# First expert layer computed transposed, with its weights loaded per tile from HBM into a ring

## The chip, the cores and the metric

One core of one Trainium2 chip runs the whole program. The metric is the device time of one execution in microseconds (us), and the kernel before is given as the median of three executions. In the profile PE is TensorE's matmul, PEld its weight load (which overlaps PE), DVE is VectorE, ACT ScalarE, POOL GpSimd and SP SyncE. A q behind an engine's name is its instruction queue, which issues DMAs.

## What is computed

The reference is a graph layer (two graph convolutions on 6250 nodes with 256 features, each with relu and batch norm) and then a mixture of experts. Only the second part is touched:

```python
x = x + gnn(layernorm(x))
x = x + ffn(layernorm(x))
# ffn, with 16 experts, top 2, H = 256, F = 512, float32:
gate_logits = x @ gate_w + gate_b
topk_vals, topk_idx = top_k(gate_logits, 2)
topk_w = softmax(topk_vals)
h = relu(einsum('bsh,ehf->bsef', x, w1) + b1)
expert_out = einsum('bsef,efh->bseh', h, w2) + b2
moe = sum(topk_w[..., None] * take_along_axis(expert_out, topk_idx), axis=2)
out = layernorm(x + moe) * gamma + beta
```

## The kernel before

The program runs stage after stage, and each engine's instructions stand in a fixed order that is written out by hand, with semaphores between the engines. The graph stages come first (to about 1565 us). Then come four stages of the mixture of experts:

- `gate_stage` (L1177, about 1567 to 1690 us) takes two tiles of 128 nodes at a time, 25 batches in all. ScalarE applies the batch norm (`zn`, L1263), TensorE transposes it back (`z_back_ps`, L1305), VectorE adds x and makes the layer norm, TensorE transposes the normalized rows (`xn_t_ps`, L1330) and multiplies them by the gate's weights (`gate_ps`, L1320). ScalarE's queue also issues two loads (L1285) that bring the first weights of all 16 experts, 8 MB, into a resident tile `ew1`, 64 KB in each partition. They stand in its order after the second `normalize`.
- `route_stage` (L1397, to about 1766 us) ranks the tokens and gives each of 114 expert tiles (MT, 128 slots each) one expert (`m.expert`). It also loads three of four slices of the second weights, `ew2`.
- `expert_stage` (L1644, about 1766 to 2256 us) is the stage of the change. A tile of 128 token rows is gathered by POOL (L1678) from `token_rows` into one of two buffers `xe`. TensorE transposes it (L1700), ScalarE copies it to `xeT` (L1741). TensorE then multiplies `xeT` as the stationary operand with 512 columns of `ew1` (L1717, chosen by the expert's number in a register), ScalarE copies the result to `hid` (L1754), TensorE transposes `hid` in four pieces into `hidT_ps` (L1707), and VectorE adds the bias column and applies relu into `hidT` (L1772). Layer 2 (L1729) multiplies `hidT` with `ew2`, VectorE scales and adds it to the bias (`ye`, L1765), and POOL adds it to `moe_sums` by an indirect DMA (L1688).
- `combine_stage` (to the end) adds the two experts' parts and makes the last layer norm.

In the expert stage the engines are a software pipeline. TensorE's loop, in iteration t, transposes `xe` of tile t, transposes `hid` of tile t-2, does layer 1 of tile t-1 and layer 2 of tile t-2. VectorE's loop, in iteration t, does `ye` of tile t-3, `hidT` of tile t-2 and `token_weight` of tile t (L1779), in this order. POOL's loop gathers tile t+1 and then adds tile t-3. A gather of tile t+2 waits until TensorE has transposed tile t and VectorE has read its weight column, since both read the same `xe` buffer:

```python
def gather(t):
    wait(pool, s_xt, t - XE + 1)
    wait(pool, s_ws, t - XE + 1)
    pool.indirect_dma_start(out=xe[t % XE][:], ...)
```

SP's part of the stage is one load: it waits for the gather of tile 1 and loads the last slice of `ew2`, 2 MB (L1669). ScalarE's queue loads the 2 MB of broadcast bias rows at the start (L1735).

Of the kernel before, what the change touches and what calls it, by code (L numbers as in the profile page):

```python
# [23 lines left out]
F32 = mybir.dt.float32  # L24
# [9 lines left out]
P = 128  # L34
N = 6250
D = 256
# [1139 lines left out]

def gate_stage(nc, m, x, gate_w, gate_b, beta, ew1):  # L1177
    RING = 3
    with ExitStack() as ctx:
# [28 lines left out]
        with nc.Block() as block:  # L1208
# [48 lines left out]
            def _(act):  # L1257
# [132 lines left out]
def route_stage(nc, m, eb1, ew2):  # L1390
# [7 lines left out]
    with ExitStack() as ctx:  # L1398
# [51 lines left out]
        with nc.Block() as block:  # L1450
            @block.sync
            def _(sp):
                sp.dma_start(m.acc[0:NPAD, :], m.rows[0:NPAD, 0:D]).then_inc(s_init, 16)
                sp.dma_start(rows1[:], eb1.rearrange("e (c p) -> (e c) p", p=P)).then_inc(s_b1, 16)
                for k in range(3):
                    sp.dma_start(m.ew2[k][:], ew2[:, k * P:(k + 1) * P, :].rearrange("e p f -> p e f")).then_inc(m.s_weights2, 16)
                sp.wait_ge(s_extra, 2)
                sp.dma_start(m.rows[:, D:RW].rearrange("(t p) d -> p t d", p=P), extras[:]).then_inc(s_exin, 16)
                sp.wait_ge(s_exin, 16)
                sp.wait_ge(s_init, 16)  # L1460
                sp.wait_ge(m.s_weights, 32)

# [180 lines left out]

def expert_stage(nc, m, ew2, eb2):  # L1644
    XE, YE = 2, 3
    with ExitStack() as ctx:
# [12 lines left out]
        xps, hps, tps, yps = ps("xe_ps"), ps("hid_ps"), ps("hidT_ps"), ps("ye_ps")  # L1659
        s_in, s_sum = [sem(f"xe_in{i}") for i in range(XE)], [sem(f"ye_summed{i}") for i in range(YE)]  # L1660
        s_xt, s_xc, s_h, s_hid, s_ht, s_hc, s_y, s_yb, s_yc, s_ws, s_w2, s_b2 = (sem(n) for n in (
            "xe_transposed", "xeT_copied", "hid_ready", "hid_copied", "hid_transposed", "hidT_copied", "ye_ready", "ye_bias_ready", "ye_copied",
            "token_weight_ready", "expert_weights2_in", "bias2_in"))

        with nc.Block() as block:
            @block.sync
            def _(sp):
                sp.wait_ge(s_in[1], 16)
                sp.dma_start(m.ew2[3][:], ew2[:, 3 * P:4 * P, :].rearrange("e p f -> p e f")).then_inc(s_w2, 16)  # L1669
                sp.wait_ge(s_w2, 16)  # L1670
                sp.wait_ge(m.s_weights2, 48)
# [22 lines left out]
            def _(pe):  # L1694
                for t in range(MT + 2):
                    if t < MT:
# [12 lines left out]
                    if 0 <= t - 1 < MT:  # L1709
                        a = t - 1  # L1710
                        if a == 0:
                            pe.wait_ge(m.s_weights, 32)
                        e = pe.value_load(m.expert[0:1, a:a + 1], min_val=0, max_val=NE - 1)
                        pe.wait_ge(s_xc, a + 1)
                        wait(pe, s_hid, a - 1)
                        for k in range(2):
                            last = pe.matmul(hps[a % 2][:], xT[a % 2][:, k, :], m.ew1[:, k, bass.ds(e, 1), :].rearrange("p o f -> p (o f)"),  # L1717
                                             start=(k == 0), stop=(k == 1))
                        last.then_inc(s_h, 1)
                    if 0 <= t - 2 < MT:  # L1720
# [7 lines left out]
                        for k in range(4):  # L1728
                            last = pe.matmul(yps[a % 2][:, 0:D], hT[:, k, :], m.ew2[k][:, bass.ds(e, 1), :].rearrange("p o f -> p (o f)"),  # L1729
                                             start=(k == 0), stop=(k == 3))  # L1730
# [3 lines left out]
            def _(act):  # L1734
                act.dma_start(b2[:].rearrange("p e n -> p (e n)"),  # L1735
                              eb2.rearrange("e n -> (e n)").rearrange("(a n) -> a n", a=1).to_broadcast([P, NE * D])).then_inc(s_b2, 16)
                for t in range(MT + 2):
# [4 lines left out]
                    if t >= 2:  # L1742
# [6 lines left out]
                        act.activation(ye[a % YE][:].unsqueeze(1), b2[:, bass.ds(e, 1), :], ACT.Copy, scale=wsel[a % 4][:]).then_inc(s_yb, 1)  # L1749
                    if 1 <= t <= MT:  # L1750
                        a = t - 1
                        act.wait_ge(s_h, a + 1)
                        wait(act, s_ht, a)
                        act.activation(hid[:], hps[a % 2][:], ACT.Copy).then_inc(s_hid, 1)  # L1754

            @block.vector
            def _(dve):
                for t in range(MT + 3):
                    if 0 <= t - 2 < MT:
                        e = dve.value_load(m.expert[0:1, t - 2:t - 1], min_val=0, max_val=NE - 1)  # L1760
                    if t >= 3:
# [4 lines left out]
                                                 op0=ALU.mult, op1=ALU.add).then_inc(s_yc, 1)  # L1766
                    if 0 <= t - 2 < MT:
# [124 lines left out]
def program(nc, x, src, dst, w0, b0, g0, bt0, w1, b1, g1, bt1, gate_w, gate_b, ew1, eb1, ew2, eb2, gamma, beta, out):  # L1892
# [11 lines left out]
    m.sem = Semaphores(nc)  # L1904
    m.s_weights, m.s_weights2 = nc.alloc_semaphore("expert_weights_in"), nc.alloc_semaphore("expert_weights2_in_early")
    with ExitStack() as ctx:
# [43 lines left out]
        with ExitStack() as big:  # L1950
            def big_sb(name, shape, dt):
                return big.enter_context(nc.sbuf_tensor(name, shape, dt))

            m.ew1 = big_sb("ew1", [P, 2, NE, FF], F32)
            m.b1t = big_sb("b1_columns", [P, NE * FF // P], F32)
            gate_stage(nc, m, x, gate_w, gate_b, beta, ew1)
# [6 lines left out]
            expert_stage(nc, m, ew2, eb2)  # L1963
        combine_stage(nc, m, gamma, out)
# [22 lines left out]
```

## Time and profile before

| | us |
|---|---|
| median of three runs (lowest, highest) | 2335.11 (2331.08, 2336.82) |
| span of the profiled execution, first to last instruction | 2334.8 |
| PE busy in it | 2008.8 (86%) |
| DVE busy | 1205.3 (52%) |
| ACT busy | 1076.2 (46%) |
| POOL busy | 479.4 (21%) |
| mean granted TensorE clock, as a share of 2.4 GHz | 0.945 |

The busy times are sums over the whole program, whose stages have different limits, so they are read stage by stage in the rows below. In a timeline row the first number is the start and the second the duration of a run of like instructions. The bracket at its end is the time for which the engine sat idle before them, and what ended it.

### The profile page before, as it was taken

What the parts mean: (1) busy time and instruction counts of PE and PEld (TensorE: products, weight loads), DVE (VectorE), ACT (ScalarE), POOL (GpSimd) and SP (SyncE); (2) the same over time, 40 slices, a digit from 0 to 9 for tenths busy, and PEclk for the clock granted to TensorE, in tenths of its full rate; (3) what the DMA queues carried; (4) which work ended last, traced back from release to release, by engine and by line L of the source; (5) the groups of instructions that cost most, each with busy time, mean ns of one, the idle gap of its engine ahead of it and who ended that gap; (6) DMA issues with size and microseconds to landing.
All of it is one profiled execution on the core that took longest, in us unless ns stands there. A gap on an engine that the chain in (4) does not pass through costs nothing. (4 is left out here: it accounts for less than half of the span.)

```text
span 2334.8 us, 38181 instructions
## 1 busy us (share of the span) xinstructions
PE 2008.8 (86%) x11502; PEld 1553.6 (67%) x11502; DVE 1205.3 (52%) x2929; ACT 1076.2 (46%) x1754; POOL 479.4 (21%) x411
## 2 busy tenths in 40 slices
PE   1689999999999998799999999965527999999950
PEld 1467777777777776678888888854425666666630
DVE  6676777676777774622222222224473444444448
ACT  0357777777777775722223222214412333333324
POOL 5650000000000000000000000003323666666634
PEclk9989999999999999899999999987858999999985
DMA  3332111111111111422222222218583444444458
GB/s 97 82 126 85 64 62 64 55 59 62 64 64 50 64 62 67 128 94 88 85 80 80 80 80 83 86 50 293 166 204 106 65 64 66 66 66 64 65 112 254
DMA packets 135580, 213.39 MB, mean 91 GB/s; under 512 B 19551, under 2 KB 112093, under 8 KB 135349
## 3 DMA queue, kind: packets, MB, share of 16 engines
q1 hardware_dynamic: 105980, 160.25, 21.1%
q0 software_dynamic: 25056, 40.61, 9.9%
q10 hardware_dynamic: 4440, 11.31, 1.4%
q8 instruction: 46, 0.75, 0.1%
q14 instruction: 58, 0.47, 0.1%
HBM read 124.33 MB, written 94.22 MB: 94 GB/s over the span
## 5 line engine op out<-in xcount | busy, mean ns | idle before, releaser
L683 PE MATMUL sum_ps_b<-h,counts 128*128 128x512 f32 x2401 | 654.1, 408 | 0.0
L1166 PE MATMUL sum_ps_p<-h,wide 128*128 128x512 f32 x2401 | 559.2, 393 | 8.6 <-DVE wide L1100 8.6
L1166 PEld LDWEIGHTS sum_ps_p<-h,wide 128*128 128x128 f32 x2401 | 448.8, 189 | 100.9 <-DVE wide L1100 9.0
L683 PEld LDWEIGHTS sum_ps_b<-h,counts 128*128 128x128 f32 x2401 | 423.8, 189 | 71.9
L706 ACT ACTIVATE counts<-group_ps 128x784 fp32r<-128x784 f32 x392 | 323.9, 826 | 202.2 <-PE group_ps L674 202.1
L1248 POOL MEMSET gate_w_sb<- 128x256 f32 x1 | 0.3, 307 | 1405.2 <-POOLq L332 1405.2
L636 DVE TENSOR_TENSOR lo_onehot<-iota,loT 128x1024 bf16<-128x1024 f16 x392 | 267.5, 682 | 0.0
L674 PEld LDWEIGHTS group_ps<-key_onehot,lo_onehot 128*128 128x128 bf16 x3136 | 177.0, 116 | 101.0 <-issue 83.4
L674 PE MATMUL group_ps<-key_onehot,lo_onehot 128*128 128x98 bf16 x3136 | 227.6, 215 | 5.8 <-DVE lo_onehot L636 5.8
L1729 PEld LDWEIGHTS ye_ps<-ew,hidT 128*128 128x128 f32 x912 | 168.6, 190 | 78.5 <-issue 60.8
L630 DVE TENSOR_TENSOR key_onehot<-key_table,keyT 128x784 bf16<-128x784 f16 x392 | 218.0, 556 | 3.3 <-PE group_ps L674 2.3
L1717 PE MATMUL hid_ps<-ew,xeT 128*128 x456 | 218.1, 601 | 0.1
L1729 PE MATMUL ye_ps<-ew,hidT 128*128 x912 | 215.5, 379 | 1.4 <-DVE hidT L1772 1.4
L714 ACT ACTIVATE count_bytes<-counts 128x768 uint8<-128x768 f32 (+1 forms) x245 | 209.9, 858 | 0.0
L1688 POOL DMA_INDIRECT moe_sums<-ye,slot_target x114 | 182.0, 1596 | 132.7 <-DVE ye L1765 132.7
L540 DVE SCALAR_TENSOR_TENSOR z_p<-sum_ps_p,dis,low_p 128x256 f32<-128x256 f32 x49 | 23.7, 484 | 343.2 <-ACT low_p L534 343.2
L534 ACT ACTIVATE low_p<-sum_ps_p,dis 128x256 f32<-128x256 f32 x49 | 23.3, 475 | 341.4 <-PE sum_ps_p L1166 341.4
L1765 DVE SCALAR_TENSOR_TENSOR ye<-ye_ps,token_weight,ye 128x256 f32<-128x256 f32 x114 | 55.1, 483 | 239.2 <-PE ye_ps L1729 239.2
L1772 DVE TENSOR_SCALAR hidT<-hidT_ps,b_columns 128x128 f32<-128x128 f32 x456 | 128.4, 344 | 40.1 <-PE hidT_ps L1707 40.0
L1678 POOL DMA_INDIRECT xe<-token_rows,slot_source x114 | 112.5, 987 | 119.2 <-POOLq L332 60.3
L1741 ACT ACTIVATE xeT<-xe_ps 128x256 f32<-128x256 f32 x114 | 43.8, 384 | 166.6 <-PE xe_ps L1700 166.6
L1754 ACT ACTIVATE hid<-hid_ps 128x512 f32<-128x512 f32 x114 | 68.1, 597 | 113.3 <-PE hid_ps L1717 113.3
(244 smaller groups left out, 2063.1 us busy)
## 6 DMA issues: line engine op xcount, KB each, us to landing
counts<-count_bytes SPq DMA_DIRECT2D x49, 784.0 KB, 3.3
bytes_in<-counts SPq DMA_DIRECT2D x49, 784.0 KB, 4.4
y_parts<-moe_sums SPq DMA_DIRECT2D x48, 256.0 KB, 3.5
ew<-in_L_ffn_w ACTq DMA_DIRECT2D x2, 4096.0 KB, 30.2
ew<-in_L_ffn_w SPq DMA_DIRECT2D x4, 2048.0 KB, 17.6
moe_sums<-zero_row POOLq DMA_DIRECT2D x1, 6784.0 KB, 22.6
z_t<-zt_b SPq DMA_DIRECT2D x49, 128.0 KB, 1.7
zt_in<-z_t SPq DMA_DIRECT2D x49, 128.0 KB, 2.2
```

The lines of the kernel that those rows point to most:

```text
L630: dve.tensor_tensor(out[:], m.iota2[:].unsqueeze(1).to_broadcast([P, 4, KEYS, 2]), column.rearrange("p (g c) -> p g c", g=4).unsqueeze(2). ...
L636: dve.tensor_tensor(out[:], m.iota4[:].unsqueeze(1).to_broadcast([P, 2, P, 4]), column.rearrange("p (g c) -> p g c", g=2).unsqueeze(2).to_ ...
L674: last = pe.matmul(group_ps[q % RING][:, 4 * g + c, 0:KEYS], lo1[q % AHEAD][:, g, :, c], key1[q % AHEAD][:, 2 * g + c // 2, :, c % 2], sta ...
L683: last = pe.matmul(s.sum_ps[1 - r][:], counts[1 - r][:, h, :], m.h[:, h, :, :].rearrange("p a d -> p (a d)"), start=(h == 0), stop=(h == N ...
L706: act.activation(counts[r][:, :, q * 16:(q + 1) * 16].rearrange("p h (v d) -> p h v d", d=BD), group_ps[q % RING][:, :, 0:KEYS].rearrange( ...
L714: act.activation(bytes_[1 - r][:, first:end, :], counts[1 - r][:, first:end, :].bitcast(F32), ACT.Copy).then_inc(s_byte, 1)
L1166: last = pe.matmul(s.sum_ps[r][:], counts[r][:, h, :], m.h[:, h, :, :].rearrange("p a d -> p (a d)"), start=(h == 0), stop=(h == NT - 1))
L1678: pool.indirect_dma_start(out=xe[t % XE][:], out_offset=None, in_=m.rows, in_offset=bass.IndirectOffsetOnAxis(ap=m.source[:, t:t + 1], axi ...
L1688: pool.indirect_dma_start(out=m.acc, out_offset=bass.IndirectOffsetOnAxis(ap=m.target[:, a:a + 1], axis=0), in_=ye[a % YE][:], in_offset=N ...
L1717: last = pe.matmul(hps[a % 2][:], xT[a % 2][:, k, :], m.ew1[:, k, bass.ds(e, 1), :].rearrange("p o f -> p (o f)"), start=(k == 0), stop=(k ...
L1729: last = pe.matmul(yps[a % 2][:, 0:D], hT[:, k, :], m.ew2[k][:, bass.ds(e, 1), :].rearrange("p o f -> p (o f)"), start=(k == 0), stop=(k = ...
L1772: last = dve.tensor_scalar(hT[:, c, :], tps[a % 2][:, c * P:(c + 1) * P], m.b1t[:, bass.ds(e * 4 + c, 1)], 0.0, ALU.add, ALU.max)
```

## The change

Layer 1 is computed transposed: each of four chunks of 128 hidden units is `hidT = w1_chunk^T x xeT`, with the weight chunk as the stationary operand and the tile's 128 columns as the moving one. So it comes out as `hidT_ps` and needs neither the copy to `hid` nor the four transposes. `hidT` has two buffers now. The resident `ew1` and its two loads are gone. SP loads 512 KB of first weights for each tile into a ring of four buffers `w1`, tile by tile, with a wait on the layer 1 of the tile that last used the buffer.

```diff
@@ gate_stage
                 normalize(0)
                 normalize(1)
-                for k in range(2):
-                    act.dma_start(m.ew1[:, k, :, :], ew1[:, k * P:(k + 1) * P, :].rearrange("e p f -> p e f")).then_inc(m.s_weights, 16)
@@ expert_stage
-        hid, hT = sb("hid", [P, FF], 1)[0], sb("hidT", [P, 4, P], 1)[0]
+        hT, w1 = sb("hidT", [P, 4, P], 2), sb("tile_w1", [P, 2, FF], WE)
@@ sync, WE = 4
+                def load_w1(t):
+                    e = sp.value_load(m.expert[0:1, t:t + 1], min_val=0, max_val=NE - 1)
+                    wait(sp, s_h, t - WE + 1)
+                    sp.dma_start(w1[t % WE][:], ew1[bass.ds(e, 1)].rearrange("o (k p) f -> p (o k) f", p=P)).then_inc(s_w1[t % WE], 16)
+
+                load_w1(0)
                 sp.wait_ge(s_in[1], 16)
                 sp.dma_start(m.ew2[3][:], ew2[:, 3 * P:4 * P, :].rearrange("e p f -> p e f")).then_inc(s_w2, 16)
+                for t in range(1, MT):
+                    load_w1(t)
@@ tensor
-                    if 0 <= t - 2 < MT:
-                        a = t - 2
-                        pe.wait_ge(s_hid, a + 1)
+                    if 0 <= t - 1 < MT:
+                        a = t - 1
+                        pe.wait_ge(s_w1[a % WE], 16 * (a // WE + 1))
+                        pe.wait_ge(s_xc, a + 1)
                         wait(pe, s_hc, a - 1)
                         for c in range(4):
-                            last = pe.transpose(tps[a % 2][:, c * P:(c + 1) * P], hid[:, c * P:(c + 1) * P], m.ident[:])
-                        last.then_inc(s_ht, 1)
...
-                        for k in range(2):
-                            last = pe.matmul(hps[a % 2][:], xT[a % 2][:, k, :], m.ew1[:, k, bass.ds(e, 1), :].rearrange("p o f -> p (o f)"),
-                                             start=(k == 0), stop=(k == 1))
+                            for k in range(2):
+                                last = pe.matmul(hps[a % 2][:, c * P:(c + 1) * P], w1[a % WE][:, k, c * P:(c + 1) * P], xT[a % 2][:, k, :],
+                                                 start=(k == 0), stop=(k == 1))
                         last.then_inc(s_h, 1)
@@ scalar
-                        act.activation(hid[:], hps[a % 2][:], ACT.Copy).then_inc(s_hid, 1)
@@ vector
-                    if 0 <= t - 2 < MT:
-                        a = t - 2
-                        dve.wait_ge(s_ht, a + 1)
-                        wait(dve, s_y, a)
+                    if 0 <= t - 1 < MT:
+                        a = t - 1
+                        dve.wait_ge(s_h, a + 1)
+                        wait(dve, s_y, a - 1)
                         for c in range(4):
-                            last = dve.tensor_scalar(hT[:, c, :], tps[a % 2][:, c * P:(c + 1) * P], m.b1t[:, bass.ds(e * 4 + c, 1)], 0.0,
+                            last = dve.tensor_scalar(hT[a % 2][:, c, :], hps[a % 2][:, c * P:(c + 1) * P], m.b1t[:, bass.ds(e * 4 + c, 1)], 0.0,
```

TensorE's order in one iteration of the expert stage, before (`ew` is the first or second weights, L1717 or L1729; register instructions stand between):

```order
L1700 MATMUL xe_ps<-ident,xe 128x128 x2
L1707 MATMUL hidT_ps<-ident,hid 128x128 x4
L1713 TENSOR_LOAD tile_expert
L1713 ISA x2
L1717 ISA
L1717 MATMUL hid_ps<-ew,xeT 128x512
L1717 ISA
L1717 MATMUL hid_ps<-ew,xeT 128x512
L1725 TENSOR_LOAD tile_expert
L1725 ISA x2
L1729 ISA
L1729 MATMUL ye_ps<-ew_0,hidT 128x256
```

And in the change (`tile_w` is the ring of first weights):

```order
L1705 MATMUL xe_ps<-ident,xe 128x128 x2
L1714 MATMUL hidT_ps<-xeT,tile_w 128x128 x8
L1722 TENSOR_LOAD tile_expert
L1722 ISA x2
L1726 ISA
L1726 MATMUL ye_ps<-ew_0,hidT 128x256
L1726 REGISTER_ALU
L1726 MATMUL ye_ps<-ew_1,hidT 128x256
```

Four transposes and two matmuls of 512 columns are gone, and eight matmuls of 128 columns with a stationary operand each stand in their place, directly behind the transposes of `xe`. The first of two register loads is gone too.

SP's order at the start of the expert stage, before:

```order
L1450 UNCONDITIONAL_BRANCH
L1666 UNCONDITIONAL_BRANCH
L1669 DMA ew_3<-in_L_ffn_w 128x16x256
L1665 UNCONDITIONAL_BRANCH
L1802 UNCONDITIONAL_BRANCH
```

And in the change:

```order
L1663 UNCONDITIONAL_BRANCH
L1666 TENSOR_LOAD tile_expert
L1666 ISA x2
L1668 ISA
L1668 DMA tile_w<-in_L_ffn_w 128x2x512
L1672 DMA ew_3<-in_L_ffn_w 128x16x256
L1666 TENSOR_LOAD tile_expert
L1666 ISA x2
L1668 ISA
L1668 DMA tile_w<-in_L_ffn_w 128x2x512
```

The load of tile 0's weights stands ahead of `ew_3`, the one of tile 1 and all 112 after it behind `ew_3` on the same queue.

## Rows read from the trace of the kernel before

**Rows 1.** Gate, expert windows: us; PE, PEld, DVE, ACT, POOL busy; clock; DMA share; GB/s.

```profile
1560.00:1690.00 130.00, 60.97 (x392) 52.45 (x392) 58.66 (x233) 56.90 (x125) 36.71 (x34) 0.78 0.69 215
...
1900.00:2014.00 114.00, 114.00 (x502) 79.17 (x501) 48.02 (x167) 41.19 (x84) 72.00 (x56) 1.00 0.42 65
```

**Rows 2.** Timeline of one iteration of the expert stage, TensorE.

```profile
2001.17 0.38 PE L1700 MATMUL xe_ps<-ident,xe 128*128 128x128 f32 x2
2001.39 0.60 PE L1707 MATMUL hidT_ps<-ident,hid 128*128 128x128 f32 x4
2001.83 1.88 PE L1717 MATMUL hid_ps<-ew,xeT 128*128 x4
2003.55 1.89 PE L1729 MATMUL ye_ps<-ew,hidT 128*128 x8
2005.27 0.38 PE L1700 MATMUL xe_ps<-ident,xe 128*128 128x128 f32 x2
```

**Rows 3.** Timeline of the same iteration, VectorE and POOL.

```profile
2000.05 0.99 POOL L1678 DMA_INDIRECT xe<-token_rows,slot_source  x1 [0.41 <-issue]
...
2001.38 0.48 DVE L1765 SCALAR_TENSOR_TENSOR ye<-ye_ps,token_weight,ye 128x256 f32<-128x256 f32 x1 [2.08 <-PE ye_ps L1729]
...
2002.14 1.60 POOL L1688 DMA_INDIRECT moe_sums<-ye,slot_target  x1 [1.10 <-DVE ye L1765]
2002.14 1.12 DVE L1772 TENSOR_SCALAR hidT<-hidT_ps,b_columns 128x128 f32<-128x128 f32 x4 [0.28 <-PE hidT_ps L1707]
...
2003.18 0.21 DVE L1779 SCALAR_TENSOR_TENSOR token_weight<-xe,slot_is_second 128x1 f32<-128x1 f32 x1
```

**Rows 4.** Timeline of the gate stage, TensorE, later in the stage.

```profile
1621.22 1.06 PE L1320 MATMUL gate_ps<-gate_w_sb,xnT 128*128 128x128 f32 x8
1622.12 0.60 PE L1330 MATMUL xn_t_ps<-ident,xn 128*128 128x128 f32 x4
```

**Rows 5.** DMA, 1790 to 2246 us: the indirect queue's share, the gather's median landing.

```profile
q0 software_dynamic: 21216, 28.96, 41.9%
...
xe<-token_rows,slot_source POOLq DMA_INDIRECT x109, 2.9
```

**Rows 6.** DMA, 1560 to 1700 us (140 us): packets, MB and share of ScalarE's queue.

```profile
q10 hardware_dynamic: 4128, 8.39, 16.0%
```

**Rows 7.** DMA, 1766 to 1790 us: KB each and median us from issue to landing.

```profile
ew<-in_L_ffn_w SPq DMA_DIRECT2D x1, 2048.0 KB, 9.1
xe<-token_rows,slot_source POOLq DMA_INDIRECT x5, 6.3
```

**Rows 8.** Timeline of the gate stage's first batches, ScalarE's queue, ScalarE and TensorE.

```profile
1570.96 8.50 ACTq L1285 DMA_DIRECT2D ew<-in_L_ffn_w  x1
...
1579.51 1.09 ACT L1263 ACTIVATE zn<-zt_gate,bn_offset,bn_scale 128x256 f32<-128x256 f32 x2 [7.64 <-issue]
...
1586.30 1.12 PE L1305 MATMUL z_back_ps<-ident,zn 128*128 128x128 f32 x4 [2.41 <-ACT zn L1263]
...
1611.74 1.12 PE L1305 MATMUL z_back_ps<-ident,zn 128*128 128x128 f32 x4 [1.66 <-ACT zn L1263]
...
1617.08 0.66 PE L1305 MATMUL z_back_ps<-ident,zn 128*128 128x128 f32 x4 [1.66 <-ACT zn L1263]
...
1620.73 0.66 PE L1305 MATMUL z_back_ps<-ident,zn 128*128 128x128 f32 x4 [1.66 <-ACT zn L1263]
```

**Rows 9.** Timeline of the expert stage's first and last iterations.

```profile
1774.49 0.38 SPq L1669 DMA_DIRECT2D ew<-in_L_ffn_w  x1
...
1782.86 3.50 PE L1717 MATMUL hid_ps<-ew,xeT 128*128 x4
...
1787.93 0.38 PE L1700 MATMUL xe_ps<-ident,xe 128*128 128x128 f32 x2
...
2243.12 0.60 PE L1707 MATMUL hidT_ps<-ident,hid 128*128 128x128 f32 x4
...
2249.02 1.99 PE L1729 MATMUL ye_ps<-ew,hidT 128*128 x8 [1.42 <-DVE hidT L1772]
```

More of the change, by code:

```diff
@@ L1171, in _, with gate_stage @@
                     steps(pe, step)
-def gate_stage(nc, m, x, gate_w, gate_b, beta, ew1):
+def gate_stage(nc, m, x, gate_w, gate_b, beta):
     RING = 3
@@ L1641, in _, with expert_stage @@
                     last.then_inc(s_used, 1)
-def expert_stage(nc, m, ew2, eb2):
-    XE, YE = 2, 3
+def expert_stage(nc, m, ew1, ew2, eb2):
+    XE, YE, WE = 2, 3, 4
     with ExitStack() as ctx:
@@ L1655, in expert_stage @@
         xe, xT, ye = sb("xe", [P, RW], XE), sb("xeT", [P, 2, P], 2), sb("ye", [P, D], YE)
-        hid, hT = sb("hid", [P, FF], 1)[0], sb("hidT", [P, 4, P], 1)[0]
+        hT, w1 = sb("hidT", [P, 4, P], 2), sb("tile_w1", [P, 2, FF], WE)
         wsel = sb("token_weight", [P, 1], 4)
         b2 = sb("bias2_rows", [P, NE, D], 1)[0]
[L1659 to L1662, printed above, removed]
+        xps, hps, yps = ps("xe_ps"), ps("hidT_ps"), ps("ye_ps")
+        s_in, s_sum, s_w1 = ([sem(f"{name}{i}") for i in range(n)] for name, n in (("xe_in", XE), ("ye_summed", YE), ("tile_w1_in", WE)))
+        s_xt, s_xc, s_h, s_hc, s_y, s_yb, s_yc, s_ws, s_w2, s_b2 = (sem(n) for n in (
+            "xe_transposed", "xeT_copied", "hidT_ready", "hidT_copied", "ye_ready", "ye_bias_ready", "ye_copied",
             "token_weight_ready", "expert_weights2_in", "bias2_in"))
@@ L1701, in _ @@
                         last.then_inc(s_xt, 1)
-                    if 0 <= t - 2 < MT:
-                        a = t - 2
-                        pe.wait_ge(s_hid, a + 1)
+                    if 0 <= t - 1 < MT:
+                        a = t - 1
+                        pe.wait_ge(s_w1[a % WE], 16 * (a // WE + 1))
+                        pe.wait_ge(s_xc, a + 1)
                         wait(pe, s_hc, a - 1)
                         for c in range(4):
-                            last = pe.transpose(tps[a % 2][:, c * P:(c + 1) * P], hid[:, c * P:(c + 1) * P], m.ident[:])
-                        last.then_inc(s_ht, 1)
[L1709 to L1715, printed above, removed]
-                        for k in range(2):
-                            last = pe.matmul(hps[a % 2][:], xT[a % 2][:, k, :], m.ew1[:, k, bass.ds(e, 1), :].rearrange("p o f -> p (o f)"),
-                                             start=(k == 0), stop=(k == 1))
+                            for k in range(2):
+                                last = pe.matmul(hps[a % 2][:, c * P:(c + 1) * P], w1[a % WE][:, k, c * P:(c + 1) * P], xT[a % 2][:, k, :],
+                                                 start=(k == 0), stop=(k == 1))
                         last.then_inc(s_h, 1)
@@ L1728, in _ @@
                         for k in range(4):
-                            last = pe.matmul(yps[a % 2][:, 0:D], hT[:, k, :], m.ew2[k][:, bass.ds(e, 1), :].rearrange("p o f -> p (o f)"),
+                            last = pe.matmul(yps[a % 2][:, 0:D], hT[a % 2][:, k, :], m.ew2[k][:, bass.ds(e, 1), :].rearrange("p o f -> p (o f)"),
                                              start=(k == 0), stop=(k == 3))
@@ L1749, in _ @@
                         act.activation(ye[a % YE][:].unsqueeze(1), b2[:, bass.ds(e, 1), :], ACT.Copy, scale=wsel[a % 4][:]).then_inc(s_yb, 1)
[L1750 to L1753, printed above, removed]
-                        act.activation(hid[:], hps[a % 2][:], ACT.Copy).then_inc(s_hid, 1)
             @block.vector
@@ L1758, in _ @@
                 for t in range(MT + 3):
-                    if 0 <= t - 2 < MT:
-                        e = dve.value_load(m.expert[0:1, t - 2:t - 1], min_val=0, max_val=NE - 1)
+                    if 0 <= t - 1 < MT:
+                        e = dve.value_load(m.expert[0:1, t - 1:t], min_val=0, max_val=NE - 1)
                     if t >= 3:
@@ L1766, in _ @@
                                                  op0=ALU.mult, op1=ALU.add).then_inc(s_yc, 1)
[L1767 to L1770 removed]
+                    if 0 <= t - 1 < MT:
+                        a = t - 1
+                        dve.wait_ge(s_h, a + 1)
+                        wait(dve, s_y, a - 1)
                         for c in range(4):
[L1772 removed]
+                            last = dve.tensor_scalar(hT[a % 2][:, c, :], hps[a % 2][:, c * P:(c + 1) * P], m.b1t[:, bass.ds(e * 4 + c, 1)], 0.0,
                                                      ALU.add, ALU.max)
@@ L1904, in program @@
     m.sem = Semaphores(nc)
-    m.s_weights, m.s_weights2 = nc.alloc_semaphore("expert_weights_in"), nc.alloc_semaphore("expert_weights2_in_early")
+    m.s_weights2 = nc.alloc_semaphore("expert_weights2_in_early")
     with ExitStack() as ctx:
@@ L1952, in big_sb @@
                 return big.enter_context(nc.sbuf_tensor(name, shape, dt))
-            m.ew1 = big_sb("ew1", [P, 2, NE, FF], F32)
             m.b1t = big_sb("b1_columns", [P, NE * FF // P], F32)
-            gate_stage(nc, m, x, gate_w, gate_b, beta, ew1)
+            gate_stage(nc, m, x, gate_w, gate_b, beta)
             m.sem.renew()
@@ L1962, in program @@
             m.sem.renew()
-            expert_stage(nc, m, ew2, eb2)
+            expert_stage(nc, m, ew1, ew2, eb2)
         combine_stage(nc, m, gamma, out)
```

1 line of the change is left out of this document (removed).

## The prediction

> **What bounds the kernel now.** I read the windows first, because the share of busy time over the program mixes stages. In the expert stage TensorE is busy for all of the 114 us of a window, at a granted clock of 1.00 (2.4 GHz), with VectorE at 48 us, ScalarE at 41, POOL at 72 and the DMA engines at 0.42 [rows 1]. So there TensorE sets the pace. The gate stage is of another kind: TensorE is busy for 61 of 130 us at a mean clock of 0.78, the DMA engines at 0.69, and waits between engines set the time [rows 1].
>
> Then the timeline of one iteration. From one `xe` transpose to the next there are 4.10 us without a gap: 0.22 for the two transposes of `xe`, 0.44 for the four of `hid`, 1.72 for layer 1 (four instructions of 512 columns) and 1.72 for layer 2 (eight of 256) [rows 2]. I count from start to start, since a matmul's duration overlaps the next one. The first and last iterations give the same: from 1787.93 to 2243.12 there are 111 iterations of 4.10 [rows 9].
>
> **The change, term by term.** All sums are against the profiled execution, whose span of 2334.8 us is within 0.3 of the median of 2335.1.
>
> *Layer 1.* The four transposes (0.44) go. The new layer 1 is four chunks by two halves of k, each again split in two for float32: 16 instructions of 128 columns, each with a weight load of its own. In all these are as many columns as before, so the lower bound is the old 1.72. The nearest row is the gate's matmul, of just this form (float32, a fresh 128x128 stationary operand, 128 columns): eight in 0.90 us, or 0.1125 each [rows 4]. Sixteen take 1.80. I take this, since it is the same instruction. The iteration is then 0.22 + 1.80 + 1.72 = 3.74 us, 0.36 less, and 111 of them save **40.0 us**. At 1.72 it would be 3.66 and 49.
>
> A rule speaks against this: the Trainium skill, TensorE: Matmul & The Clock Gate, Part 3, says that a weight load overlaps a running matmul only when it targets another row group, and here all 16 use the whole array. By that rule each pair pays for its load too. The trace disagrees at this shape: eight such pairs fit in 0.90 us. It is the fourth rival.
>
> *What else leaves.* ScalarE's copy to `hid` and one register load of TensorE lie beside TensorE's work and are counted at nothing. VectorE's `hidT` now starts after layer 1, with 1.72 us of layer 2 and 0.22 of transposes before the next layer 1 and more before its reader, against 1.12 us of work [rows 3]. So TensorE does not wait for it.
>
> *The last iterations.* From 2243.12 the old kernel still needs about 7.9 us (two rounds of `hid` transposes, one layer 1, two layers 2, a wait of 1.42) [rows 9]. The new one needs one layer 1 and two layers 2, 1.80 + 1.72 + 1.72 and 0.2 for the last to drain, 5.4. That saves **2.5 us**.
>
> *The start.* The load of tile 0's weights joins the first gathers. 8.39 MB on ScalarE's queue took 16.0% of 140 us, 22.4 us of all 16 engines [rows 6], so the 0.52 MB of a tile takes 1.40, and I let everything start 1.3 us later. Tile 1's weights stand behind the 2 MB of `ew_3` on the same queue. That lands 9.1 us after its issue at 1774.49 [rows 7, 9], so now at about 1774.5 + 1.3 + 9.1 = 1784.9, and tile 1's weights at 1786.3. Layer 1 of tile 1, at the lower clock still (before, the same columns took 3.50 us [rows 9]), ends at 1789.9, layer 2 of tile 0 at 1791.6, and iteration 3 starts there instead of at 1787.93. That costs **3.7 us**, with bounds of 0 and 7.
>
> *The gate stage.* The issue of the second of the two loads of `ew1` holds ScalarE's queue for 8.50 us, and the `zn` behind it starts after an idle 7.64 [rows 8]. That stall goes, and the fifth batch's transpose moves from 1586.30 to about 1579. After it the DMA queues were still loaded and the batches came late: the tenth batch's transpose is at 1617.08, so five took 30.8 us. An undisturbed batch takes 5.34 us when TensorE is at the lower clock (1611.74 to 1617.08) and 3.65 at the full one (1617.08 to 1620.73) [rows 8]. Which it will be is not known. I take two at 5.34 and three at 3.65, 21.6 in all, so the tenth comes at 1600.9: **16 us** saved. All slow gives 11, all fast 19.5.
>
> Sum: -40.0 - 2.5 + 3.7 - 16.2 = -55.0, so 2334.8 - 55.0 = 2279.8, and with the 0.3 to the median **2280 us**.
>
> **What is late next: the gather.** This is what the forecast hangs on. A gather of tile t+2 needs `token_weight` of tile t, and in VectorE's order that stands behind `hidT`, which has moved behind layer 1. Let T be the start of the `xe` transposes, 2001.17 in the rows. Before, `hidT` started 0.31 us after TensorE was through (2001.83 to 2002.14), and `token_weight` ended 1.25 after that, at 2003.39 [rows 2, 3]. From VectorE's end to POOL's start it is 0.28 (`ye` ends at 2001.86, its POOL step starts at 2002.14). So the gather can start at T + 0.22 + 1.80 + 0.31 + 1.25 + 0.28 = T + 3.86, where before POOL's own work held it until T + 2.98. It must land by T + 2 x 3.74 = T + 7.48. So it may take 3.62 us from issue to landing, and its median was 2.9 [rows 5]. Past 3.62 the period is (3.86 + landing) / 2. POOL itself needs 1.60 + 0.41 + 0.99 and a little between them [rows 3], 3.3 in 3.74.
>
> The weight loads add to this. The indirect queue has 41.9% of 4.10 us [rows 5], 1.72 us a tile, and a tile's weights 1.40 [rows 6]: 3.12 of 3.74, a share of 83%. The ring is three tiles deep, so the load's own latency is covered. SP issues it after layer 1, at about T + 2.3, well before the gather's issue at T + 3.86, and the two overlap in part only. I expect a landing of 3.1 to 3.6.
>
> **The rivals.**
>
> *1. The gather comes a little late.* If its rows wait for a whole load of weights, it lands after 2.9 + 1.40 = 4.3 us and the period is 4.08: 0.34 x 111 = 38 us back, 2318 us. For it speaks the share of 83%, against it the order of the issues. By the Trainium skill, DMA: Bandwidth & Descriptors, Queues, rings and completion order, an engine alternates between queues only after a whole packet of typically 9 to 17 descriptors. That would make this the usual case. The trace does not show the two queues against each other at this size. Chance 0.25.
>
> *2. A backlog: slower.* With `ew_3` in flight the gathers landed after 6.3 us, not 2.9 [rows 5, 7]. If the weight loads and the indirect queue do not fit beside each other, each gather meets such a backlog. At 6.3 the period is 5.08, which makes 2429 us. But then the share is 61% and the backlog would drain, so I take half way, 5.2: 4.53 and 2368 us. It decides from a landing of 4.74 us on (period 4.30, 2342 us). Against it: loads here come one by one, not as 2 MB. Chance 0.08.
>
> *3. Gains cancel.* A landing of 4.5 (period 4.18) and a gate stage that saves 11 give 2334. Chance 0.05.
>
> *4. Weight loads not hidden.* A load took 79.17 / 501 = 0.158 us [rows 1]. Sixteen pairs of 0.158 + 0.1125 are 4.33 and the period 6.27: 2561 us. Against it stands [rows 4]. Chance 0.01.
>
> **How the numbers follow.** The forecast has 0.61. Its own range is 2264 (layer 1 at 1.72: -9; gate stage 19.5: -3; no loss at the start: -4) to 2295 (gate stage 11: +5; start +7: +3; a period 0.06 longer). To leave out no more than 2 in 10, the range goes on through the first rival, to 2320. A measurement tells 0.3%, 7 us, from no change. Forecast and first rival are faster by more, 0.86; the third rival is the same, 0.05; the second and fourth are slower, 0.09.
>
> **What would show it.** In the windows of the expert stage, TensorE stays at 114 of 114 us and the DMA share rises to 0.8. The period between `xe` transposes is 3.74 and 16 matmuls take 1.80. The gather lands within 3.6 us. In the gate stage the tenth batch's transpose comes at about 1601 us, if the stage starts where it did, and no `zn` waits 7 us. Wrong would be: a TensorE that waits for the `xe` gather each iteration (first or second rival), or for `tile_w`, which I count at nothing after the start.

## The result, and the profile after

The changed kernel takes **2315.0 us** (median of 4, 2314.1 to 2317.9) where the kernel before, on the same chip, takes 2336.0 (2331.1 to 2339.1). The ratio is 0.9914, with an interval of 0.9902 to 0.9926: 21 us faster, where 55 were forecast. The time lies in the range, and near the first rival's 2318, not near the forecast of 2280. The profiled span is 2312.5 us, 22.3 less than before.

The windows come first (us; busy time of TensorE, its weight loads, VectorE, ScalarE, POOL, each with its count; granted clock; DMA share; GB/s): one of the gate stage, two of the expert stage.

```profile
1560.00:1690.00 130.00, 55.94 (x392) 47.88 (x392) 75.77 (x253) 56.53 (x125) 51.57 (x52) 0.80 0.63 192
...
1786.00:1900.00 114.00, 107.94 (x737) 97.44 (x738) 48.90 (x169) 25.37 (x57) 73.67 (x58) 1.00 0.75 198
1900.00:2014.00 114.00, 109.95 (x750) 99.18 (x750) 50.14 (x174) 25.49 (x57) 73.85 (x57) 1.00 0.77 197
```

Against [rows 1], TensorE is no longer busy for all of the expert stage: 4 to 6 us of 114 are idle. The loss is larger than that (the profile's ends of matmuls are modelled): a mean iteration takes 4.05 us and an undisturbed one 3.73, so some 9 us of 114 are lost. The DMA share went from 0.42 to 0.77, not to the 0.83 of the sum, since each tile takes longer than assumed. The clock is 1.00 (2.4 GHz), as before.

The waits of 1790 to 2200 us (engine, line, who ended the wait; us in all, times, longest) name the cause of the idle time, and the DMA view of the same stretch gives the queues and the landings.

```profile
PEld xe_ps L1705 <- DMA xe<-token_rows,slot_source: 39.0, 55, 2.0
...
PE xe_ps L1705 <- DMA xe<-token_rows,slot_source: 19.0, 26, 1.6
```

```profile
q1 hardware_dynamic: 27717, 53.43, 40.9%
q0 software_dynamic: 19578, 26.86, 35.6%
q8 instruction: 24, 0.39, 0.4%
...
tile_w<-in_L_ffn_w SPq DMA_DIRECT2D x102, 512.0 KB, 4.1
...
xe<-token_rows,slot_source POOLq DMA_INDIRECT x102, 3.2
```

The only wait of TensorE that costs anything is the one for the gather. `tile_w`, the new load, does not appear once the stage runs.

The timeline of two iterations shows what an undisturbed one takes and what a late one looks like.

```profile
1989.85 0.38 PE L1705 MATMUL xe_ps<-ident,xe 128*128 128x128 f32 x2
...
1990.07 1.95 PE L1714 MATMUL hidT_ps<-xeT,tile_w 128*128 128x128 f32 x16
...
1991.85 1.89 PE L1726 MATMUL ye_ps<-ew,hidT 128*128 x8
1992.16 1.13 DVE L1764 TENSOR_SCALAR hidT<-hidT_ps,b_columns 128x128 f32<-128x128 f32 x4 [1.63 <-PE hidT_ps L1714]
...
1993.21 0.21 DVE L1771 SCALAR_TENSOR_TENSOR token_weight<-xe,slot_is_second 128x1 f32<-128x1 f32 x1
...
1993.58 0.38 PE L1705 MATMUL xe_ps<-ident,xe 128*128 128x128 f32 x2
...
1994.17 0.99 POOL L1683 DMA_INDIRECT xe<-token_rows,slot_source  x1 [0.35 <-PE xe_ps L1705]
...
1998.52 0.44 PE L1705 MATMUL xe_ps<-ident,xe 128*128 128x128 f32 x2 [1.04 <-DMA xe<-token_rows,slot_source]
```

From T = 1989.85 to 1993.58 are 3.73 us: 0.22 for the transposes, 1.78 for the 16 matmuls of layer 1, 1.73 for layer 2. That is the forecast iteration. But the gather starts at 1994.17, which is T + 4.32, and not at T + 3.86. It lands 4.3 us later, and the iteration from 1993.58 takes 4.94. The gather's bracket names a transpose of `xe`, but the one that it waits for had been done for 3.9 us. What it follows is `token_weight`: in this trace 9 of 10 gathers start 0.75 or 0.76 us after it.

Where the time went, in the two profiled executions (us):

| stretch | before | after | difference | forecast |
|---|---|---|---|---|
| gate stage, first `z_back` to last `gate_ps` | 115.4 | 98.5 | -16.9 | -16.2 |
| route stage, last `gate_ps` to the issue of `bias_rows` | 80.2 | 77.1 | -3.1 | 0 |
| issue of `bias_rows` to iteration 3 | 21.4 | 27.05 | +5.6 | +3.7 |
| 111 iterations | 455.2 | 450.1 | -5.1 | -40.0 |
| last iterations | 7.9 | 5.4 | -2.5 | -2.5 |

(The rest of the 22.3 us is a start of the gate stage that is 0.7 us earlier, and 0.3 us more after the last iterations.) In the gate stage the batches' transposes now come undisturbed; [rows 8] are those of before.

```profile
1574.06 1.12 PE L1303 MATMUL z_back_ps<-ident,zn 128*128 128x128 f32 x4 [1.73 <-DMA gate_b_sb<-in_L_ffn_gate_b]
1576.26 1.12 PE L1303 MATMUL z_back_ps<-ident,zn 128*128 128x128 f32 x4 [1.08 <-ACT zn L1263]
1579.89 1.11 PE L1303 MATMUL z_back_ps<-ident,zn 128*128 128x128 f32 x4 [1.66 <-ACT zn L1263]
1585.23 0.66 PE L1303 MATMUL z_back_ps<-ident,zn 128*128 128x128 f32 x4 [1.66 <-ACT zn L1263]
...
1599.83 0.66 PE L1303 MATMUL z_back_ps<-ident,zn 128*128 128x128 f32 x4 [1.66 <-ACT zn L1263]
```

The fifth batch comes at 1579.89, one batch takes 5.34 us, and from 1585.23 on each takes 3.65. The tenth is there at 1599.83, against a forecast of 1600.9. A transpose of four takes 1.12 us in the slower batches and 0.66 in the others: the two levels of the clock (granted 0.50, 1.2 GHz, from 1574 to 1580 us and 1.00, 2.4 GHz, from 1586 to 1600).

### The profile page after: what moved, and what is told of

The parts are those of the page before. It is cut to its first block and busy times, and to the rows that moved or that the text cites. A ratio compares the mean times of both kernels' runs of the same rounds, so it can differ in the third digit from the quotient of the medians.

```text
span 2312.5 us, 39779 instructions
## 1 busy us (share of the span) xinstructions
PE 1972.7 (85%) x12414; PEld 1617.6 (70%) x12414; DVE 1206.7 (52%) x2929; ACT 1007.9 (44%) x1640; POOL 479.6 (21%) x411
## 5 line engine op out<-in xcount | busy, mean ns | idle before, releaser
L1714 PE MATMUL hidT_ps<-xeT,tile_w 128*128 128x128 f32 x1824 | 226.0, 278 | 4.9 <-DMA tile_w<-in_L_ffn_w 4.8
L1714 PEld LDWEIGHTS hidT_ps<-xeT,tile_w 128*128 128x128 f32 x1824 | 216.0, 194 | 5.8 <-DMA tile_w<-in_L_ffn_w 5.7
L1102 ACT ACTIVATE wide<-bytes_in 128x2432 fp32r<-128x2432 uint8 x49 | 109.3, 2232 | 5.8 <-DMA bytes_in<-counts 5.8
```

The lines of the kernel that those rows point to most:

```text
L1714: last = pe.matmul(hps[a % 2][:, c * P:(c + 1) * P], w1[a % WE][:, k, c * P:(c + 1) * P], xT[a % 2][:, k, :], start=(k == 0), stop=(k == 1))
```

## The experiments

All but the last two share one question: what makes the gather late? **Theory A**: it is released too late by the order on VectorE and POOL and by its two buffers. **Theory B**: the weight loads take the DMA engines from it. Times are medians; ratios are to the kernel before, run on the same chip; mean periods are over the 111 iterations.

**Three buffers for the gather.** The gather then doesn't need `token_weight` of the tile before last.

```diff
-    XE, YE, WE = 2, 3, 4
+    XE, YE, WE = 3, 3, 4
```

> The changed kernel with three buffers for the gathered rows instead of two; nothing else. Theory A (the gather starts too late): the gather of tile t+2 waits for tile t's buffer, which VectorE frees only behind hidT, so it starts 4.32 us after tile t's transpose and has 3.14 us to land, and the weight loads lengthen some landings past that. With a third buffer the gather is free of that wait, starts behind the previous scatter (about 2.98) and has some 4.5 us: the period falls from 4.05 to 3.73, time about 2315 - 36 = 2279 us. Theory B (the DMA engines are the bound: weights and indirect queue together need about 4.05 us a tile whatever the order): no change, 2310 to 2318 us.

Measured: 2297.9 us (2290.1 to 2299.3), ratio 0.9825 [0.9807, 0.9844], a mean period of 3.87.

**`token_weight` ahead of `hidT` on VectorE.** Here the buffers stay at two, and only the order changes.

```diff
                     if 0 <= t - 1 < MT:
                         a = t - 1
...
+                    if t < MT:
+                        dve.wait_ge(s_in[t % XE], 16 * (t // XE + 1))
...
+                        dve.scalar_tensor_tensor(out=wsel[t % 4][:], in0=xe[t % XE][:, D + 1:D + 2], scalar=m.second[:, t:t + 1],
+                                                 in1=xe[t % XE][:, D:D + 1], op0=ALU.mult, op1=ALU.add).then_inc(s_ws, 1)
```

(The same lines leave their place behind `hidT`.)

> The changed kernel with VectorE's weight column (token_weight) of tile t moved ahead of hidT of tile t-1 in its order; still two buffers. Theory A: the buffer is free about 1.1 us after the transpose, so the gather starts as soon as POOL is through with its scatter; period 3.73, about 2279 us, as with three buffers. Theory B: 2310 to 2318 us.

Measured: 2294.5 us (2292.1 to 2295.8), ratio 0.9822 [0.9806, 0.9838], a mean period of 3.84.

The DMA view of 1800 to 2180 us, first with three buffers:

```profile
xe<-token_rows,slot_source POOLq DMA_INDIRECT x99, 4.3
```

and with `token_weight` first:

```profile
xe<-token_rows,slot_source POOLq DMA_INDIRECT x99, 4.3
```

In both the gather now starts at T + 2.87, right behind POOL's own scatter, and may take 4.60 us. Its median landing grew from 3.2 to 4.3 us. Both edits gain about 20 us, by different means, so the late release is real. Both fall 15 to 19 us short of theory A's number, and theory B's 2310 us is missed too. What is left is again TensorE waiting for single gathers.

**Four loads only**, and **half of each load**.

```diff
-                for t in range(1, MT):
+                for t in range(1, WE):
                     load_w1(t)
...
-                        pe.wait_ge(s_w1[a % WE], 16 * (a // WE + 1))
+                        if a < WE:
+                            pe.wait_ge(s_w1[a % WE], 16)
```

> The changed kernel in which only the first four tiles load first weights; all later tiles use what lies in the four ring buffers, so 110 of 114 loads (58 MB) are left out and layer 1 of those tiles is computed with other weights. The order on every engine but SP is kept. Theory A: the late start of the gather alone does not cost anything, since a landing of 2.9 us (as before the change) fits into 3.14; period 3.73, about 2279 us. Theory B: 3.73 as well. A third theory C (the order alone makes the gather late, the loads have nothing to do with it): stays near 2315 us.

Measured: 2304.9 us (2299.4 to 2306.6), ratio 0.9861 [0.9844, 0.9877], a mean period of 3.94.

```diff
-                    sp.dma_start(w1[t % WE][:], ew1[bass.ds(e, 1)].rearrange("o (k p) f -> p (o k) f", p=P)).then_inc(s_w1[t % WE], 16)
+                    if t < WE:
+                        sp.dma_start(w1[t % WE][:], ew1[bass.ds(e, 1)].rearrange("o (k p) f -> p (o k) f", p=P)).then_inc(s_w1[t % WE], 16)
+                    else:
+                        sp.dma_start(w1[t % WE][:, 0:1, :], ew1[bass.ds(e, 1), 0:P, :].rearrange("o p f -> p o f")).then_inc(s_w1[t % WE], 16)
```

> The changed kernel in which the tiles from the fifth on load only the first 128 of 256 rows of their weights (256 KB instead of 512); the other half of the buffer keeps old weights, so layer 1 is computed with a wrong second half. Theory A: landings lengthen less, mean period between 3.73 and 4.05, about 2285 to 2300 us. Theory B: DMA work falls by 0.7 us a tile and the period is 3.73, about 2279 us. Theory C: 2315 us.

Measured: 2306.0 us (2303.3 to 2307.4), ratio 0.9869 [0.9852, 0.9885], a mean period of 3.95.

The window of 1800 to 2180 us with four loads only, its landing and its wait:

```profile
1800.00:2180.00 380.00, 368.25 (x2525) 335.37 (x2524) 168.66 (x584) 86.53 (x194) 250.76 (x195) 1.00 0.44 69
```

```profile
xe<-token_rows,slot_source POOLq DMA_INDIRECT x97, 2.8
```

```profile
PEld xe_ps L1705 <- DMA xe<-token_rows,slot_source: 22.7, 28, 1.7
```

Without the weight loads the DMA share is back at 0.44, the median gather lands in 2.8 us, under the 3.14 it has, and yet TensorE waits for 28 gathers of 97. So the loads explain 10 us of the missing 35, and theory B fails as the main cause. Something else makes about one gather in four late, by up to 1.7 us. With half loads the median landing is 2.8 us as well, and the time that of four loads only: a load of half the length costs nothing that these runs can tell. All the theories of these two expectations missed: they had 2279 or 2315 us for four loads, and 2279, 2285 to 2300 or 2315 for half loads.

**Four buffers, and the gather two tiles ahead.** This is the changed kernel in full, with room for a gather of up to 8.3 us.

```diff
-    XE, YE, WE = 2, 3, 4
+    XE, YE, WE = 4, 3, 4
...
+                gather(1)
...
-                    if t + 1 < MT:
-                        gather(t + 1)
+                    if t + 2 < MT:
+                        gather(t + 2)
```

> The changed kernel with four buffers for gathered rows and POOL gathering two tiles ahead instead of one; all weight loads kept. A gather then has some 8 us to land. Theory A2 (the gather's landing against its deadline is all that holds the period above 3.73, and what made three buffers fall short was landings of 4.3 us and now and then 5.5): period 3.73 without exceptions, 2312.5 - 36 = 2277 us for the span. Theory B (DMA engines are the bound at about 3.85 us a tile): as three buffers, 2294 to 2298 us.

Measured: **2280.7 us** (2279.4 to 2282.6), ratio 0.9765 [0.9749, 0.9781]. It beats both kernels. Its window, its queues and landings:

```profile
1800.00:2180.00 380.00, 380.00 (x2647) 353.97 (x2646) 176.63 (x612) 90.50 (x203) 262.45 (x203) 1.00 0.89 213
```

```profile
q0 software_dynamic: 19572, 26.84, 50.7%
q1 hardware_dynamic: 27732, 53.46, 38.0%
...
tile_w<-in_L_ffn_w SPq DMA_DIRECT2D x101, 512.0 KB, 4.5
...
xe<-token_rows,slot_source POOLq DMA_INDIRECT x101, 4.4
```

Theory A2 had 2277 us for the span, and it is 2277.5. TensorE is busy for all of the 380 us, every iteration takes 3.73 or 3.74, and this at a DMA share of 0.89 and with the slowest gathers of all (median 4.4). The forecast's 2280 is what the edit gives once the gather cannot be late.

**The same with four loads only** (the edits of the two kernels together).

> The same deep gather, with the first weights loaded for the first four tiles only (110 loads left out, other weights in layer 1). Theory A2: the weight loads cost nothing once the gather is early, so this equals the deep gather with all loads, about 2277 us within 3. Theory B: clearly below it, 2277 against 2296.

Measured: 2282.0 us (2278.1 to 2282.0), ratio 0.9768 [0.9752, 0.9784].

```profile
xe<-token_rows,slot_source POOLq DMA_INDIRECT x101, 2.9
```

With the gather issued early, 101 loads of 512 KB cost nothing: 2280.7 with them, 2282.0 without. What they do is to lengthen the gather's landing, from 2.9 to 4.4 us.

**More instructions on SyncE.** The trace with four loads shows transfers on queue q8, named instruction, at the time of the late gathers. Of its 26 iterations over 3.85 us in 380, 22 have one while the gather is in flight; of the 71 others two have. That gave theory D: such a transfer delays the gather. The first trial of it added instructions to an engine whose fetches are not these.

```diff
+                s_spare = sem("spare")
+                for t in range(4, MT):
+                    sp.wait_ge(s_h, t)
+                    for i in range(63):
+                        sp.sem_inc(s_spare, 1)
```

> The kernel with four loads only (2305 us, mean period 3.94) in which SP issues 63 more instructions for every tile, increments of a semaphore that nobody waits for. Theory D (what makes every fourth or fifth gather late there is the refill of an instruction buffer, 16 KB over the same DMA engines, about once in 17 us): the number of instruction transfers in the stage roughly doubles, late gathers become more frequent, mean period about 4.1 and about 2320 us. Theory E (the lateness has another cause, such as a beat between the engines): the same 2305 us.

Measured: 2304.3 us (2302.3 to 2305.1), ratio 0.9862 [0.9846, 0.9879]; with four loads alone it was 2304.9. The DMA view of 1800 to 2180 us, with four loads and then with the added instructions:

```profile
q8 instruction: 24, 0.39, 0.4%
q14 instruction: 21, 0.17, 0.1%
```

```profile
q14 instruction: 69, 0.57, 0.5%
q8 instruction: 24, 0.39, 0.4%
```

SyncE's instructions are fetched by q14, 8 KB at a time, and three times as many do no harm. The q8 transfers stayed at 24.

**More instructions on TensorE**, with two gather buffers and with four.

```diff
+            s_spare = sem("spare")
...
+                        if a >= 4:
+                            for i in range(32):
+                                pe.sem_inc(s_spare, 1)
```

> The kernel with four loads (weights loaded for the first four tiles only, so the first layer of the others is computed from other tiles' weights), with 32 increments of an unused semaphore per tile in TensorE's instructions from the fifth tile on. Theory D2 (what makes one gather in four late is the refill of TensorE's instructions: one 16 KB transfer of 1.1 to 1.3 us on a single DMA engine, every 16 us, behind which that engine's part of a gather waits): more instructions mean more refills, some 37 where 25 were in 380 us, so late gathers every second or third tile instead of every fourth, the mean period 3.94 -> 4.02, and 2304.9 -> about 2313 us. Theory E (the refills only happen to stand beside late gathers): refills go up and the period stays 3.94, so 2305 us, or, if the added instructions cost TensorE's own time, as much as in the next run.

> The same 32 increments per tile on TensorE, in the kernel with four loads and four gather buffers (gather issued two tiles ahead; the first layer's weights again loaded for four tiles only). It prices the increments themselves: gathers have 3.7 us more to land, so a refill can't make one late. By theory D2 the period stays 3.73 and the time 2282 us (2278 to 2284) while the refills go up as in the run before. Rival: the increments take TensorE's own time, 32 of some 4 to 15 ns each, so the period goes to 3.8 to 4.2 (2290 to 2335 us), and the run before says nothing without this one.

Measured: 2589.5 us (2586.6 to 2594.3), ratio 1.1096 [1.1079, 1.1114], and 2600.8 us (2598.9 to 2601.0), ratio 1.1137 [1.1119, 1.1154]. This is the rival of the second expectation, at six times its upper price: in the deep kernel the iterations are 2.9 us longer, 91 ns for each increment, and so say the medians (319 us for 32 increments in each of 110 tiles). With 6.5 us or more an iteration no gather was late, so the pair says nothing on refills and lateness. It does say whose stream q8 is. The first of the two, 1800 to 2180 us:

```profile
xe<-token_rows,slot_source POOLq DMA_INDIRECT x58, 2.8
```

```profile
q8 instruction: 22, 0.36, 0.4%
```

That is one transfer in 2.6 tiles, and 24 in 97 tiles (one in 4.0) without the increments. If one transfer of 16 KB carries a fixed number of instructions, 32 more a tile make 1/2.6 - 1/4.0 = 0.13 transfers more, or some 240 instructions for each. The transfers also follow the tiles and not the time: the deep kernels have 25 in 102 tiles of 3.73 us, four loads only 24 in 97 tiles of 3.94, again one in four. So q8 carries TensorE's instructions.

**What the late gathers show without a further edit.** In the kernel with four loads, a gather with such a transfer in flight, and the next one without:

```profile
q8 instruction: 1, 0.02, 4.7%
...
xe<-token_rows,slot_source POOLq DMA_INDIRECT x1, 4.5
```

```profile
xe<-token_rows,slot_source POOLq DMA_INDIRECT x1, 2.8
```

The first is the DMA view of 1878.8 to 1881, the second that of 1882.5 to 1885. 4.7% of 16 engines over 2.2 us are 1.65 us on one engine, and the gather is late by 1.7. This is the longest of the 24 transfers; they take 0.9 to 1.6 us, with a median of 1.1. The lateness also follows the place, by the packets' own times in the trace. One transfer that began 0.7 us after its gather went with a landing of 3.2 us, one at 1.0 with 3.5, eight at 1.1 to 1.33 with 3.3 to 3.8, thirteen at 1.39 to 1.66 with 3.6 to 4.6, and one at 2.6, shortly before a usual landing, with 2.9. In the first 23 the gather lands 1.1 to 1.4 us after the transfer's end, whenever that is, as if some of its rows had waited for the transfer to end.

In the deep kernel with four loads the gather starts 1.45 us earlier in the iteration, and the same kind of transfer falls 2.7 to 3.6 us behind it (but for two of 25), when most gathers have landed. The profile tells about half of the landings there: the 17 of a gather with a transfer behind it have a mean of 3.1 us, the 33 others 3.2. (One gather in eight lands after about 3.9 us in that kernel, for a reason that was not looked for.) So the transfer is not slow together with the gather by a common cause; it matters where it meets the rows in flight.

The changed kernel itself shows the same. Its iterations have 35.6 us more than 3.73 us each would make, and 24.9 of these lie in the 29 iterations whose gather had a q8 transfer in flight; of the four loads' 22.0 us it is 17.5. This is a pattern in traces of kernels made for another purpose, strong but not a test. The run that should have changed it alone did not.

**The kernel before, with its loads of `ew1` moved** from ScalarE's queue in the gate stage to SyncE's at the end of the route stage.

```diff
@@ gate_stage
-                for k in range(2):
-                    act.dma_start(m.ew1[:, k, :, :], ew1[:, k * P:(k + 1) * P, :].rearrange("e p f -> p e f")).then_inc(m.s_weights, 16)
@@ route_stage
+                for k in range(2):
+                    sp.dma_start(m.ew1[:, k, :, :], ew1[:, k * P:(k + 1) * P, :].rearrange("e p f -> p e f")).then_inc(m.s_weights, 16)
```

> The kernel before the change, with its two loads of resident first weights taken from ScalarE's queue in the gate stage and issued from SP's queue near the end of the route stage; layer 1 as before. It does the gate part of the change alone. Theory: the 20 us by which the changed kernel reaches its expert stage earlier come from these loads alone, so about 2335 - 20 = 2315 us, plus at most 3 if the 8 MB are still on their way at the stage's first gathers. Rival (part of the 20 us is from freed memory or other parts of the change): above 2322 us.

Measured: 2322.0 us (2320.0 to 2322.4), ratio 0.9936 [0.992, 0.9953]. From the first `z_back` to the last `gate_ps` it takes 100.0 us (115.4 before, 98.5 after); to the issue of `bias_rows` 178.3 (195.6 and 175.6). So 15 of the change's 21 us come from two loads that are no longer in the gate stage, and have nothing to do with the transposed layer. The theory's 2315 to 2318 us are missed, and the time lies on the edge of the rival's "above 2322". But the traces speak for the loads alone. The eleven traces of kernels with the transposed layer have 175.6 to 180.1 us to the issue of `bias_rows`, and 178.3 lies among them. And in this trace the gate stage starts 3.2 us later than before, after graph stages that are the same; over all the traces that start varies by 6 us.

The loads did more than hold ScalarE's queue. Up to the fifth batch the change gains 5.7 us from the start of the stage, and from the fifth to the tenth 10.8. The DMA view and the waits of these batches in the kernel before, 1586 to 1618 us, show what slowed them:

```profile
q10 hardware_dynamic: 2542, 5.14, 42.8%
```

```profile
ACT zn L1263 <- DMA zt_gate<-z_t: 5.4, 3, 2.5
```

ScalarE's queue (q10) has 42.8% of the DMA engines there, and `zn` waits for its input. The mean granted clock is 0.64 in 1586 to 1617 us, and 1.00 with the change.

**Tile 1's weights ahead of `ew_3`**, in the deep kernel.

```diff
                 load_w1(0)
+                load_w1(1)
                 sp.wait_ge(s_in[1], 16)
...
-                for t in range(1, MT):
+                for t in range(2, MT):
```

> The changed kernel with four gather buffers and the gather two tiles ahead (full computation), and the first weights of tile 1 issued ahead of the last resident weights, instead of behind them. The first expert iterations waited for that load. Theory: the start of the stage is shorter by 3 to 5 us, so 2280.6 -> 2276 us (2275 to 2278). Rival: the transfers share the DMA engines whatever their order, what is put back is then waited for in its place, and the time stays within 1.5 us of 2280.6.

Measured: 2279.5 us (2275.1 to 2280.0), ratio 0.9759 [0.9746, 0.9772], against 0.9765. TensorE's layer 1 of tile 1 in the deep kernel, and with the edit:

```profile
1767.30 3.78 PE L1715 MATMUL hidT_ps<-xeT,tile_w 128*128 128x128 f32 x16 [4.92 <-DMA tile_w<-in_L_ffn_w]
```

```profile
1760.83 2.84 PE L1716 MATMUL hidT_ps<-xeT,tile_w 128*128 128x128 f32 x16
```

The wait of 4.92 us is gone. Instead TensorE is idle for 1.9 us ahead of the first layer 2, which needs `ew_3`. From the issue of `bias_rows` to the transposes of tile 4 it is 26.5 us, where it was 29.3: 2.8 saved in the trace, but 1.1 between the medians, with intervals that overlap. Theory and rival both have a part; the size is not settled.

## Why the forecast missed, step by step

- **Layer 1, -0.36 a tile: right.** 16 matmuls take 1.78 us (forecast 1.80) and the undisturbed period is 3.73 (3.74); with the gather out of the way it holds for every tile. The fourth rival is out: weight loads of about 190 ns hide behind matmuls at this shape, 16 pairs in 1.78 us. The rule of the Trainium skill (TensorE: Matmul & The Clock Gate, Part 3) that such loads don't overlap is contradicted by this measurement.
- **What else leaves, and `hidT`: right.** TensorE waits neither for ScalarE nor for VectorE.
- **Last iterations: right**, -2.5 as forecast.
- **Gate stage: right**, -16.9 for -16.2. The one stall was priced from its row, and the batches after it by the two levels of the clock. One batch was slow, not two. The run with moved loads shows the cause by itself: its gate stage takes 100.0 us.
- **Start: mis-sized.** +5.6 for +3.7, within the bounds of 0 and 7. Tile 1's weights landed so late that layer 1 of tile 1 waited 4.8 us.
- **Route stage: not in the sum.** -3.1 us. A wait of VectorE for the bias columns is 8.63 us before and 5.49 after, since the load of the bias rows lands 27.0 us after its issue before and 23.8 after. Every kernel here without loads in the gate stage has 77 to 79 us in this stretch, also the one with the loads moved (78.3). Why that load lands later was not followed further; the cause stays open.
- **The gather: this step failed.** The sum has no term for it, because the expected landing of 3.1 to 3.6 us was held against an allowed 3.62. It cost 0.32 us a tile, 36 us in all. The start was put at T + 3.86, and it is T + 4.32. The term that was mis-sized is the last: 0.28 us from VectorE's end to POOL's start, taken from the scatter's step [rows 3]. For the gather it is 0.75 (`token_weight` ends at 1993.42, the gather starts at 1994.17), and 0.75 again where POOL had been idle for 0.84 us before. The trace of the kernel before had this number:

```profile
2004.15 0.99 POOL L1678 DMA_INDIRECT xe<-token_rows,slot_source  x1 [0.41 <-issue]
```

`token_weight` ends at 2003.39 there [rows 3], so the gather follows it by 0.76 us. The prediction took POOL's own work for what held that start at T + 2.98. But the same step behind a scatter takes 0.30 us in the kernels with three and four buffers, and in the kernel before none of 100 gathers starts less than 0.75 us after `token_weight`. So the gather may take 3.14 us, not 3.62. The expected landing of 3.1 to 3.6 was right for the median (3.2), and it was wrong to let a median decide. A gather that is late by x costs x, and an early one gives nothing back. With the limit set at the median, every slow landing counts.
- **The first rival had the time (2318 for 2315), not the mechanism.** It let every gather wait for one whole load, landing at 4.3. In this kernel most do not. The missing 35 us are, by the periods, 0.21 a tile that stay when the loads are gone (23 us; 17.5 of the 22.0 read in the trace are in iterations whose gather had a fetch of TensorE's instructions beside it) and 0.11 a tile with the loads (13 us; 10 between the medians). Where the gather does start in the middle of a load, its landing goes from 2.9 to 4.4, and 1.5 is close to a load's 1.40 [rows 6]. The Trainium skill's statement that an engine changes queues only after a whole packet (DMA: Bandwidth & Descriptors, Queues, rings and completion order) would explain it. No run here shows it, since the traces do not tell on which of the 16 engines a packet ran. The second rival's backlog (a landing of 6.3) and the third's cancelling did not come: the median landing is 3.2, and the gate stage gave its 16.

## What to carry to other kernels

When an edit shortens the bounding engine's loop, list each transfer's release, its allowed time and its landing anew, and take the delay from release to start from a row of the same instruction, not of a neighbour on the same engine. If the allowed time is near the median landing, the gain is lost in the tail. Here one more level of lookahead, two small buffers, turned 21 us into 56. And read apart what a bundled edit contains: most of what this one brought came from taking 8 MB of loads out of a stage in which they held ScalarE's queue and then shared the DMA engines with the stage's own inputs.

## What was unexpected of the hardware

- TensorE's instructions come in 16 KB transfers on queue q8, each 0.9 to 1.6 us long, one in 16 us here. A gather with one beside its rows landed up to 1.7 us late; with four loads only, 23 of 24 such gathers landed 1.1 to 1.4 us after the transfer's end.
- A bare semaphore increment cost TensorE 91 ns: 32 of them a tile made the deep kernel with four loads 319 us slower over 110 tiles.
- A DMA share of 0.89 of all 16 engines did not slow this stage at all, while one of 0.44 with a short lookahead left TensorE idle for 12 of 380 us. The share says little by itself.
- POOL started an indirect gather 0.75 us after VectorE's release (kernel before and after), and a scatter 0.28 us after it (kernel before).
